# First step of a linear attention in an order of its own, and layer norms by halves of two tiles, in a two-layer kernel on eight cores

## The chip, the cores and the metric

The kernel runs on all 8 cores of one Trainium2 chip. Each core does the whole computation for its own 2 of the 16 sequences, and the cores do not exchange anything. The metric is the device time in microseconds of the slowest core. Engines are named as the profile names them: PE is the matrix engine TensorE (PEld its weight loads), DVE is VectorE, ACT is ScalarE, POOL is GpSimd, and SP is SyncE, which issues the DMA transfers.

## The reference, cut to what matters

```python
x = _layernorm(x + softmax_attention(x, L0))          # 16 heads of 16, causal
x = _layernorm(x + ternary_silu_ffn(x, L0))           # 256 -> 704 -> 256
x = _layernorm(x + gated_delta_attention(x, L1))      # 16 key heads, 32 value heads of 128
x = _layernorm(x + nvfp4_gelu_ffn(x, L1))             # 256 -> 2048 -> 256

# gated delta attention
qkv = silu(causal_conv4(W_qkv @ x))                   # q, k: 16 heads, v: 32 heads
q = l2norm(q) / sqrt(128); k = l2norm(k)
g = -exp(A_log) * softplus(W_a x + dt_bias); beta = sigmoid(W_b x)
state = state * exp(g); delta = (v - state k) * beta
state = state + k delta^T; o = state q                # 256 steps in time
out = W_out (norm_w * rmsnorm(o) * silu(W_z x))
```

x is 16 x 256 x 256 in float32, so a core has 512 rows of 256, kept as X, four tiles of 128 rows. Every layer norm works row by row, so tiles are independent of each other in it.

## The kernel before, in words

Four blocks follow each other: softmax attention, network f0, linear attention, network f1. At the end of a block all engines meet before the next one starts. Inside a block each engine runs its own written-out list of instructions, and semaphores hold an engine until what it reads or overwrites is ready. Nothing is reordered at run time except where an engine waits.

**Networks (gated_ffn).** The hidden dimension is cut into pieces of 128: 6 in f0 (the last of 64) and 16 in f1. For piece i PE makes gate and up (12 matmuls of 512 columns), ACT applies the activation, DVE multiplies, ACT and DVE split the product into a high and a low part, and two pieces later (LAG = 2) `down(i - 2)` adds 12 matmuls of 256 columns into four banks, one for each tile of rows. After the last piece `down` runs for the last two pieces one after the other, all four tiles each. Then come the residual in two halves, and class Norm with tiles=4: four bn_stats, four bn_aggr, one add of epsilon, one power on POOL, four row scalings on DVE. f0 then turns the rows (eight transposes into two banks), ACT keeps the high part and DVE the low part of the turned rows, XH and XL, which the next block's matmuls read. f1 has such a norm at its start too (`before`, on linear attention's result) with its transposes; there POOL also scales f1's first weights, ACT splits them for pieces 0 and 1, and DVE makes their low parts.

**Linear attention.** One step is one key head (two value heads, both sequences). `steps` runs front, then step(n) for n = 0 to 14, then ending. In step n every engine works on several heads at once through `heads_at(n)`: `later` = n + 2, `ahead` = n + 1 (projection, convolution, norms and matrices of the next head), `now` = n (the inverse of a triangular matrix in levels 0 to 6: PE level_left, DVE mask, PE level_right, ACT keep_x and keep_t), `solving` = n - 1 and `output` = n - 2. In step 0 there is nothing to solve or to put out, but the values of head 0 still have to be convolved, and that work is written into the step under `if n == 0`. Banks: YB = 0, XB = 1 and 2 for the levels, WB = 3 for the solve, PB = 4 to 7 for the projections of K, Q, V0, V1. `turn_v` turns the values into banks 6 and 7, which are the banks of the projections of V0 and V1, so the next head's `project` of V0 and V1 waits for `v_kept`, ACT's copy of the turned values. `identities(lv)` fills Y16 of a level with identity matrices on DVE (128 x 1024 in half precision), once for each of the 7 levels. `kqv_low` makes the low part of the next weights on POOL, and frees their buffer for SP's next load. The lines of the profile: L1490 is conv, L1582 mask, L1592 first_t, L1501 scan, L1505 unit_k, L1515 and L1522 matrices, L1614 identities, L1754 project (L1769 in front), L1940 level_left, L1957, L1959 and L1960 level_right, L1826 turn_v, L1216 scale_out, L1268 silu, L1069 kqv_low, L1148 m16, L1138 minus_i, L1097 off_diagonal, L46, L53, L56, L61, L68, L76, L85 and L93 the norm's parts in order, L590 down, L617 gate and up.

The first matmuls of a step n are level_left(n, 0); they wait for m16(n), two instructions on POOL after DVE's first half of matrices(n, 1), which in turn waits for keys(n, 1) on PE.

## Time and profile before

| | us |
|---|---|
| median of 3 runs | 743.22 (741.75 to 743.95) |
| profiled execution, its own time | 742.03 |
| span of its slowest core (core 6) | 739.9 |
| spans of all eight cores | 736.4 to 739.9 |
| softmax attention, and f0 to the end of its tail | 0 to 114.8 |
| linear attention: front | 114.8 to 133.8 |
| step 0, from level_left(0, 0) to level_left(1, 0) | 133.76 to 169.12 |
| step 1 | 169.12 to 198.12 |
| the other 13 steps | 198.12 to 604.16 |
| ending | 604.16 to 654.4 |
| f1, with the norm ahead of it and behind it | 654.4 to 739.9 |

Times inside the execution count from the start of core 6's span. The own time of an execution is that of the slowest core with what lies around its span, here 2.1 us.

### The profile page before, as it was taken

The numbers are of one execution on the slowest core, as the hardware profiler recorded it, in microseconds if no ns is written. First come the engines' busy times: TensorE is split into PE (matmuls) and PEld (weight loads), VectorE is DVE, ScalarE is ACT, GpSimd is POOL, SyncE is SP. The second block draws the span as 40 slices with busy tenths as digits, with TensorE's granted clock in tenths as the row PEclk, the third lists the DMA queues.
The fourth block names the chain that finished last, engine by engine and source line by source line (L and its number), as shares of the span: only waits on it lengthen the run. The fifth ranks groups of instructions, "written<-read, shape, count | busy, mean of one in ns | idle before, by whom it ended". The sixth has DMA issues, their size and how long they took to land. (4 is left out here: it accounts for less than half of the span.)

```text
span 739.9 us, 15953 instructions; the slowest of 8 cores (736.4 to 739.9 us)
## 1 busy us (share of the span) xinstructions
PE 657.2 (89%) x6155; PEld 559.7 (76%) x6155; DVE 537.3 (73%) x964; ACT 436.2 (59%) x994; POOL 386.6 (52%) x395
## 2 busy tenths in 40 slices
PE   6996868768999999999999999999999999759995
PEld 4764655547788878888798887888889788648885
DVE  2694356988797887978879788787887864555554
ACT  2352526446676776767667676676766765335441
POOL 2341513435467666666667666675666554244530
PEclk9998787989999999999999999999999999969998
DMA  7700001412404033040422403224041114800000
GB/s 247 259 2 1 1 0 35 87 29 59 101 1 102 7 95 74 29 101 2 101 33 70 102 1 101 33 70 101 3 101 27 47 30 86 114 0 1 1 1 28
DMA packets 23593, 42.27 MB, mean 57 GB/s; under 512 B 5088, under 2 KB 11872, under 8 KB 22752
## 3 DMA queue, kind: packets, MB, share of 16 engines
q1 hardware_dynamic: 23248, 41.01, 22.9%
q8 instruction: 49, 0.80, 0.4%
q10 hardware_dynamic: 272, 0.26, 0.1%
q14 instruction: 24, 0.20, 0.1%
HBM read 40.64 MB, written 0.62 MB: 56 GB/s over the span
## 5 line engine op out<-in xcount | busy, mean ns | idle before, releaser
L1490 DVE SCALAR_TENSOR_TENSOR conv_out<-delta_banks,taps_head,conv_out 128x510 f32<-128x510 f32 (+2 forms) x192 | 139.7, 740 | 3.1 <-ACT conv_out L1216 0.6
L1582 DVE TENSOR_TENSOR y<-delta_banks,c_level 128x512 f16<-128x512 f32 x112 | 77.8, 694 | 45.9 <-PE delta_banks L1940 45.2
L1515 DVE TENSOR_TENSOR delta_matrices<-delta_banks,decay 128x768 f32<-128x768 f32 x60 | 54.5, 948 | 13.3 <-PE delta_banks L1839 13.3
L1216 ACT ACTIVATE conv_out<-delta_banks,taps_head 128x512 f32<-128x512 f32 x64 | 43.8, 684 | 34.0 <-PE delta_banks L1754 28.3
L1114 POOL TENSOR_TENSOR y_cols_low<-XT,y_cols_high 128x1024 fp32r<-128x1024 f32 x14 | 33.1, 2367 | 54.3 <-ACT y_cols_high L1264 54.3
L1362 ACT ACTIVATE x<-delta_banks 128x512 f16<-128x512 f32 x80 | 47.4, 592 | 22.0 <-PE delta_banks L1960 22.0
L1959 PE MATMUL delta_banks<-y,t 128*128 128x64 f16 x640 | 49.7, 195 | 8.0 <-DVE y L1582 7.8
L1959 PEld LDWEIGHTS delta_banks<-y,t 128*128 128x128 f16 x640 | 41.5, 98 | 20.2 <-DVE y L1582 12.4
L1367 ACT ACTIVATE t<-delta_banks 128x512 f16<-128x512 f32 x80 | 48.1, 602 | 12.0 <-PE delta_banks L1960 12.0
L1754 PE MATMUL delta_banks<-XT_high,w_kqv_high 128*128 128x512 f32 x120 | 52.0, 434 | 0.8 <-ACT v_rows L1308 0.8
L1084 POOL TENSOR_TENSOR qk_squares<-conv_out 128x512 f32<-128x512 f32 x32 | 33.5, 1047 | 31.9 <-ACT conv_out L1268 31.9
L1960 PE MATMUL delta_banks<-t,y 128*128 128x64 f16 x640 | 49.2, 194 | 0.0
L1754 PE MATMUL delta_banks<-XT_high,w_kqv_low 128*128 128x512 f32 x120 | 48.0, 400 | 0.0
L1754 PE MATMUL delta_banks<-XT_low,w_kqv_high 128*128 128x512 f32 x120 | 47.9, 399 | 0.0
L567 POOL TENSOR_TENSOR f_gate_up_weights<-f_values,delta_matrices 128x512 f32<-128x512 fp8e4 x16 | 23.1, 1441 | 40.8 <-DVE f_down_low L549 27.8
L1069 POOL TENSOR_TENSOR w_kqv_low<-w_kqv_head,w_kqv_high 128x1024 fp32r<-128x1024 f32 (+1 forms) x16 | 41.7, 2608 | 5.0 <-ACT w_kqv_high L1224 5.0
L1501 DVE TENSOR_TENSOR_SCAN decay<-decays_spread,decay_seeds 128x256 f32<-128x256 f32 x60 | 43.5, 728 | 0.0
L1268 ACT ACTIVATE conv_out<-conv_out 128x512 f32<-128x512 f32 x64 | 40.3, 630 | 5.1 <-DVE conv_out L1490 3.0
L1960 PEld LDWEIGHTS delta_banks<-t,y 128*128 128x128 f16 x640 | 41.6, 98 | 0.2
L1118 POOL TENSOR_TENSOR o_gain<-o_gain_in,c_mhalf 128x8 f32<-128x8 f32 x14 | 23.2, 1660 | 30.1 <-DVE o_gain_in L1530 30.0
L1899 PE MATMUL delta_banks<-w_out_high,y_cols_high 128*128 128x256 f32 x120 | 35.6, 297 | 2.6 <-DVE y_cols_low L1565 2.6
L1600 DVE TENSOR_TENSOR residual<-delta_banks,v_rows 128x512 fp32r<-128x512 f32 x32 | 22.0, 687 | 21.0 <-PE delta_banks L1982 21.0
(267 smaller groups left out, 2159.6 us busy)
## 6 DMA issues: line engine op xcount, KB each, us to landing
decays_spread<-decay_scratch SPq DMA_DIRECT2D x15, 768.0 KB, 8.0
w_kqv_head<-in_w_in SPq DMA_DIRECT2D x16, 512.0 KB, 9.0
w_z_head<-in_w_in SPq DMA_DIRECT2D x16, 256.0 KB, 6.9
w_out_head<-in_w_out SPq DMA_DIRECT2D x15, 256.0 KB, 8.2
up_words<-in_pg SPq DMA_DIRECT2D x1, 1024.0 KB, 9.6
up_words<-in_pu SPq DMA_DIRECT2D x1, 1024.0 KB, 12.0
up_words<-in_pd SPq DMA_DIRECT2D x1, 1024.0 KB, 14.2
delta_matrices<-in_sg SPq DMA_DIRECT2D x8, 128.0 KB, 6.1
```

The source lines that it names most:

```text
L1069: g.tensor_tensor(wL[:, :, cols], w[:, :, cols], wH[:, :, cols], ALU.subtract).then_inc(s["kqv_low"], 1)
L1216: a.activation(cv[:, ct, :], bank[:, PB[ct], :], ACT.Copy, scale=cw[:, m % 2, ct, 3:4]).then_inc(s["conv_scaled"], 1)
L1268: a.activation(cv[:, ct, :], cv[:, ct, :], ACT.Silu).then_inc(s["silu_done"], 1)
L1362: a.activation(halves(flat(X16), lv, 0), packed(bank[:, XB[0], :], lv), ACT.Copy).then_inc(s["x_kept"], 1)
L1367: a.activation(halves(flat(T16), lv, 1), packed(bank[:, XB[1], :], lv), ACT.Copy).then_inc(s["t_kept"], 1)
L1490: v.scalar_tensor_tensor(acc[:, :, lag:256], raw[:, :, 0:256 - lag], cw[:, m % 2, ct, 3 - lag:4 - lag], acc[:, :, lag:256], ALU.mult, ALU. ...
L1501: v.tensor_tensor_scan(D[:, k, 0:256], aspread[:, k, 0:256] if m else bank[:, SB[k], 0:256], seed[:, k, :], 0.0, ALU.mult, ALU.add).then_i ...
L1515: v.tensor_tensor(MP2[:, m % 3, 2 * b:2 * b + 2, part, :], bank[:, keys_bank(m, b, part), 0:384].unsqueeze(1).to_broadcast([P, 2, 384]), D ...
L1582: v.tensor_tensor(Y16[:, lv, :, :].rearrange("p g (b two s) -> p g b two s", two=2, s=1 << lv)[:, :, :, 0, :], bank[:, YB, :].rearrange("p ...
L1754: ins = t.matmul(bank[:, PB[ct], :], a[:, kk, ct * P:ct * P + P], b[:, kk, :], start=kk == 0 and k == 0, stop=kk == 1 and k == 2)
L1959: t.matmul(packed(bank[:, XB[0], o:o + 64], lv), T16[:, g, blocks[k]], halves(Y, lv, 0), start=True, stop=True)
L1960: last = t.matmul(packed(bank[:, XB[1], o:o + 64], lv), Y, halves(T16[:, g, blocks[k]], lv, 1), start=True, stop=True)
```

## The change

1. A class HalvesNorm does a norm over two halves of two tiles each (tiles 0, 1 and 2, 3; or, `stepped`, tiles 0, 2 and 1, 3), with statistics, power, row scaling, transposes (a pair of banks for each half), high and low parts for each half. It takes the place of Norm(4) at the end of f0 and f1 and at the start of f1. The softmax attention keeps Norm(2).
2. The last two `down` of a network run as: pieces 14 and 15 for tiles 0 and 1, then pieces 14 and 15 for tiles 2 and 3 (4 and 5 in f0). Statistics of a half follow its residual at once.
3. The norm at the start of f1 is made in linear attention: its object is handed over, and half 0 gets its statistics on DVE between the last two additions to X, and its power on POOL at the end of POOL's list.
4. Linear attention's step 0 gets lists of its own, `first_step`, on POOL, ACT, DVE and PE. The values of head 0 are turned into bank WB, one half after the other, so that the projections of V0 and V1 of head 1 wait only for head 0's convolution out of banks 6 and 7.
5. The identities of levels 0 to 4 move to DVE's front, those of levels 5 and 6 to the end of ACT's front. In step 0 `kqv_low(2)` on POOL comes after both `off_diagonal`, and `minus_i(0)` ahead of both squares.

```diff
@@ gated_ffn
-        norm = Norm(ctx, nc, name + "_norm", 4)
+        norm = HalvesNorm(ctx, nc, name + "_norm", False)
-        tail_banks = [bank[:, 0, :], bank[:, 1, :]]
-        before = Norm(ctx, nc, name + "_before", 4) if scaled_by is not None else None
-        before_banks = [bank[:, 4, :], bank[:, 5, :]]
+        tail_banks = [bank[:, k, :] for k in range(4)]
+        before_banks = [bank[:, 4 + k, :] for k in range(4)]
...
                     if i == 0:
-                        before.gpsimd_rstd(nc, pool, c["mhalf"], 0)
-            norm.gpsimd_rstd(nc, pool, c["mhalf"], 0)
+                        before.gpsimd_rstd(nc, pool, c["mhalf"], 1)
+            for u in range(2):
+                norm.gpsimd_rstd(nc, pool, c["mhalf"], u)
...
-            for i in range(IT - LAG, IT):
-                down(i)
+            for half in range(2):
+                for i in range(IT - LAG, IT):
+                    down(i, (2 * half, 2 * half + 1))
...
-                before.vector_stats(nc, dve, X, 0)
-                before.vector_var(nc, dve, 0)
-                before.vector_rows(nc, dve, X, 0)
-                for i in range(2):
-                    rest_of_weights(dve, v, i)
-                before.vector_low(nc, dve, before_banks, XH, XL, 0)
+                before.vector_stats(nc, dve, X, 1)
+                before.vector_var(nc, dve, 1)
+                for u in range(2):
+                    before.vector_rows(nc, dve, X, u)
+                rest_of_weights(dve, v, 0)
+                for u in range(2):
+                    before.vector_low(nc, dve, before_banks, XH, XL, u)
+                rest_of_weights(dve, v, 1)
...
-            dve.wait_ge(s["res"], 2)
-            norm.vector_stats(nc, dve, X, 0)
-            norm.vector_var(nc, dve, 0)
-            norm.vector_rows(nc, dve, X, 0)
+                dve.wait_ge(s["res"], half + 1)
+                norm.vector_stats(nc, dve, X, half)
+                norm.vector_var(nc, dve, half)
+            for u in range(2):
+                norm.vector_rows(nc, dve, X, u)
@@ linear_attention, banks
+        def turned_bank(m, half):
+            return 6 + half if m else WB
@@ POOL
+            def first_step():
+                seeds(1)
+                minus_i(0)
+                for which in range(2):
+                    square(1, which)
+                rnorm(1)
+                for b in range(2):
+                    off_diagonal(1, b)
+                kqv_low(2)
+                keep_left(0)
+                m16(1)
+                z_low(0)
...
                 wo_low(last)
+                after.gpsimd_rstd(nc, pool, c["mhalf"], 0)
@@ ACT, the end of front
                 kq_high(1)
+                for lv in (5, 6):
+                    a.activation(Y16[:, lv, :, :].rearrange("p g (k t) -> p (g k) t", k=4), c["ident16"][:, :].unsqueeze(1).to_broadcast([P, 8, P]), ACT.Copy)
+
+            def first_step():
+                scale_out(0, V1)
+                kqv_high(1)
+                keep_y(0)
+                keep_first_sums(1)
+                scale_out(1, K)
+                first_norms(1)
+                scale_out(1, Q)
+                silu(0, V0)
+                keep_x(0, 1)
+                keep_t(0, 1)
+                silu(0, V1)
+                keep_x(0, 2)
+                silu(1, K)
+                keep_t(0, 2)
+                keep_v(0, 0)
+                keep_x(0, 3)
+                keep_t(0, 3)
+                silu(1, Q)
+                keep_v(0, 1)
+                scale_out(1, V0)
+                keep_t(0, 4)
+                keep_x(0, 4)
+                scale_out(1, V1)
+                keep_sums(1)
+                norms(1)
+                keep_x(0, 5)
+                keep_t(0, 5)
+                kqv_high(2)
+                silu(1, V0)
+                z_high(0)
+                keep_whole(0, 6)
+                silu(1, V1)
+                for half in range(2):
+                    keep_v(1, half)
@@ DVE
             def front():
+                identities(0)
                 dve.wait_ge(s["kq_high"], 1)
                 v.tensor_tensor(wL[:, :, 0:256], w[:, :, 0:256], wH[:, :, 0:256], ALU.subtract).then_inc(s["kq_low"], 1)
+                identities(1)
...
-                identities(0)
+                identities(2)
...
+                identities(3)
                 for k in range(3):
                     scan(0, k)
...
-                identities(1)
                 first_matrices(0, 1)
+                identities(4)
+
+            def first_step():
+                mask(0, 0)
+                first_t(0)
+                first_matrices(1, 1)
+                mask(0, 1)
+                for ct in (V0, V1):
+                    for lag in (1, 2, 3):
+                        conv(0, ct, lag)
+                mask(0, 2)
+                for lag in (1, 2, 3):
+                    conv(1, K, lag)
+                mask(0, 3)
+                for lag in (1, 2, 3):
+                    conv(1, Q, lag)
+                mask(0, 4)
+                for lag in (1, 2, 3):
+                    conv(1, V0, lag)
+                mask(0, 5)
+                scan(1, 0)
+                scan(1, 1)
+                unit_k(1)
+                scan(1, 2)
+                mask(0, 6)
+                scan(1, 3)
+                conv(1, V1, 1)
+                matrices(1, 0)
+                conv(1, V1, 2)
+                conv(1, V1, 3)
+                matrices(1, 1)
...
                 add_half(last, 0)
+                dve.wait_ge(s["added"], N * 2 - 1)
+                after.vector_stats(nc, dve, X, 0)
+                after.vector_var(nc, dve, 0)
                 add_half(last, 1)
@@ PE, project
+                elif m == 1:
+                    pe.wait_ge(s["conv_done"], ct + 1)
                 else:
                     pe.wait_ge(s["v_kept"], m * 2 - (1 if ct == V0 else 0))
@@ PE
+            def first_step():
+                level_left(0, 0)
+                first_sums(1)
+                project(1, K)
+                level_left(0, 1)
+                turn_first_sums(1)
+                project(1, Q)
+                level_right(0, 1)
+                project(1, V0)
+                level_left(0, 2)
+                project(1, V1)
+                level_right(0, 2)
+                turn_v(0, 0)
+                level_left(0, 3)
+                level_right(0, 3)
+                turn_v(0, 1)
+                level_left(0, 4)
+                level_right(0, 4)
+                sums(1)
+                level_left(0, 5)
+                turn_sums(1)
+                level_right(0, 5)
+                level_left(0, 6)
+                rk_cast(1)
+                keys(1, 0)
+                level_right(0, 6)
+                keys(1, 1)
+                for half in range(2):
+                    turn_v(1, half)
```

## Rows read from the trace of the kernel before

**Rows 1.** The page: engines over the span, then 40 equal slices of it.
```profile
PE 657.2 (89%) x6155; PEld 559.7 (76%) x6155; DVE 537.3 (73%) x964; ACT 436.2 (59%) x994; POOL 386.6 (52%) x395
...
PEclk9998787989999999999999999999999999969998
```

**Rows 2.** Windows by stage: length, busy per engine, granted clock, DMA share, GB/s.
```profile
133.76:169.12 35.36, 22.91 (x222) 17.36 (x221) 30.48 (x41) 19.15 (x37) 13.16 (x16) 0.86 0.33 73
169.12:198.12 29.00, 26.33 (x283) 22.45 (x283) 23.38 (x34) 20.93 (x52) 13.15 (x16) 1.00 0.25 51
198.12:604.16 406.04, 387.48 (x4082) 340.62 (x4083) 336.98 (x508) 288.43 (x687) 262.99 (x261) 1.00 0.24 58
```

**Rows 3.** Timeline of DVE in step 0: start, duration, instruction.
```profile
141.34 0.75 DVE L1614 COPY y<-ident 128x1024 f16<-128x1024 f16 x2
142.01 4.52 DVE L1490 SCALAR_TENSOR_TENSOR conv_out<-delta_banks,taps_head,conv_out 128x510 f32<-128x510 f32 x6
146.45 2.44 DVE L1614 COPY y<-ident 128x1024 f16<-128x1024 f16 x3
...
154.18 2.83 DVE L1501 TENSOR_TENSOR_SCAN decay<-decays_spread,decay_seeds 128x256 f32<-128x256 f32 x1
...
157.52 0.68 DVE L1501 TENSOR_TENSOR_SCAN decay<-decays_spread,decay_seeds 128x256 f32<-128x256 f32 x1
...
166.72 1.82 DVE L1515 TENSOR_TENSOR delta_matrices<-delta_banks,decay 128x768 f32<-128x768 f32 x2 [0.85 <-PE delta_banks L1839]
```

**Rows 4.** Timeline of POOL in the same step.
```profile
154.12 2.35 POOL L1069 TENSOR_TENSOR w_kqv_low<-w_kqv_head,w_kqv_high 128x1024 fp32r<-128x1024 f32 x1
...
167.83 1.23 POOL L1148 TENSOR_SCALAR_AFFINE_SELECT m<-delta_matrices 128x512 f16<-128x512 f32 x2 [1.46 <-DVE delta_matrices L1515]
```

**Rows 5.** Timeline of PE in the same step.
```profile
142.15 1.09 PE L1826 MATMUL delta_banks<-c_ident,conv_out 128*128 128x128 f32 x8 [2.23 <-ACT conv_out L1268]
...
150.20 0.20 PE L1959 MATMUL delta_banks<-y,t 128*128 128x64 f16 x1 [1.53 <-DVE y L1582]
...
157.66 0.24 PE L1959 MATMUL delta_banks<-y,t 128*128 128x64 f16 x1 [2.52 <-DVE y L1582]
```

**Rows 6.** Windows inside step 0, columns as in rows 2.
```profile
142.15:147.00 4.85, 4.02 (x15) 3.23 (x16) 4.71 (x7) 3.59 (x7) 0.98 (x1) 0.65 0.22 56
147.00:157.20 10.20, 5.25 (x76) 3.43 (x75) 10.13 (x13) 6.64 (x13) 6.14 (x6) 1.00 0.00 0
157.20:164.10 6.90, 5.22 (x48) 4.48 (x48) 4.38 (x7) 1.10 (x3) 1.23 (x2) 0.51 0.16 26
```

**Rows 7.** Timeline of SP: the issue of head 3's weights.
```profile
161.16 0.55 SPq L1017 DMA_DIRECT2D w_kqv_head<-in_w_in  x1
```

**Rows 8.** The page: DMA issues, size and median time to landing.
```profile
w_kqv_head<-in_w_in SPq DMA_DIRECT2D x16, 512.0 KB, 9.0
```

**Rows 9.** Timeline of DVE in the tail of f0.
```profile
104.19 0.69 DVE L702 TENSOR_TENSOR f_down_scaled<-f_banks,f_ds 128x512 f32<-128x512 f32 x1 [1.55 <-PE f_banks L590]
...
113.22 1.29 DVE L93 TENSOR_TENSOR XT_low<-f_banks,XT_high 128x512 fp32r<-128x512 f32 x2 [1.73 <-ACT XT_high L85]
```

**Rows 10.** Timeline of DVE in the softmax attention's norm of two tiles.
```profile
71.50 0.73 DVE L68 TENSOR_SCALAR X<-X,sa_norm_mean_var,sa_norm_rstd 128x256 f32<-128x256 f32 x2 [0.82 <-POOL sa_norm_rstd L61]
73.60 0.76 DVE L93 TENSOR_TENSOR XT_low<-sa_banks,XT_high 128x256 fp32r<-128x256 f32 x2 [1.37 <-ACT XT_high L85]
```

**Rows 11.** Chain that ended last, in order of time, at the start of f1.
```profile
657.62 1.18 DVE X L68
```

**Rows 12.** Timeline of ACT and PE at the start of f1.
```profile
659.86 0.40 ACT L639 ACTIVATE f_down_high<-f_down_weights 128x256 fp32r<-128x256 f32 x1
...
661.09 1.09 ACT L85 ACTIVATE XT_high<-f_banks 128x512 fp32r<-128x512 f32 x2 [0.82 <-PE f_banks L76]
```

**Rows 13.** Timeline of DVE in the tail of f1.
```profile
731.19 1.41 DVE L707 SCALAR_TENSOR_TENSOR X<-f_banks,X 128x512 f32<-128x512 f32 x2 [1.42 <-PE f_banks L590]
732.63 1.41 DVE L46 BATCH_NORM_STATS2 f_norm_stats<-X 128x6 f32<-128x256 f32 x4
```

More of the change, by code:

```diff
@@ L583, in _, with down @@
             t = nc.tensor
-            def down(i):
+            def down(i, tiles=range(4)):
                 m = sizes[i]
                 pe.wait_ge(s["h_low"], i + 1)
-                for tt in range(4):
+                for tt in tiles:
                     for k, (a, b) in enumerate(((hH, dH), (hH, dL), (hL, dH))):
@@ L661, in _ @@
             if out is None:
-                norm.scalar(nc, act, tail_banks, None, XH, 0)
+                for u in range(2):
+                    norm.scalar(nc, act, tail_banks, XH, u)
         @block.vector
@@ L986, in heads_at, with steps @@
             return of(n + 2), of(n + 1), of(n), of(n - 1), of(n - 2)
-        def steps(front, step, ending):
+        def steps(front, first_step, step, ending):
             front()
-            for n in range(N - 1):
+            first_step()
+            for n in range(1, N - 1):
                 step(n)
@@ L1200, in ending @@
                 wo_low(last)
-            steps(front, step, ending)
+                after.gpsimd_rstd(nc, pool, c["mhalf"], 0)
+            steps(front, first_step, step, ending)
         @block.scalar
@@ L1474, in ending @@
                     y_high_half(last, t)
-            steps(front, step, ending)
+            steps(front, first_step, step, ending)
         @block.vector
@@ L1731, in ending @@
                 add_half(last, 0)
+                dve.wait_ge(s["added"], N * 2 - 1)
+                after.vector_stats(nc, dve, X, 0)
+                after.vector_var(nc, dve, 0)
                 add_half(last, 1)
-            steps(front, step, ending)
+            steps(front, first_step, step, ending)
         @block.tensor
@@ L2056, in step @@
                 solving(first, 0)
-                if n == 0:
-                    turn_first_sums(1)
                 ahead(project, Q)
                 now(level_right, 1)
-                if n == 0:
-                    for half in range(2):
-                        turn_v(0, half)
                 solving(residual, 0)
@@ L2153, in ending @@
                     out_half(last, h)
-            steps(front, step, ending)
+            steps(front, first_step, step, ending)
 def program(nc, a, out, NB=16, NH=16):
```

116 lines of the change are left out of this document (76 added, 40 removed).

## The prediction

> **What bounds the kernel now.** I read the page first. PE is busy for 89% of the span and its granted clock is near full almost everywhere [rows 1]. Then I cut the span into stages. The 13 steps from 198.12 on take 406.04 / 13 = 31.2 us each, with PE busy for 387.48 of 406.04: there PE is the bound, and this change adds and removes nothing. Step 0 takes 35.36 us, longer than step 1 with 29.00 us, although it has neither a solve nor an output. PE works for 22.91 us of it and DVE for 30.48 us [rows 2], so the first thing to see is that DVE's list sets step 0. DVE's timeline shows where it goes: five identity copies of 0.75 + 2.44 = 3.19 us, and one scan that takes 2.83 us where its like takes 0.68 us [rows 3]. POOL's `kqv_low(2)` runs from 154.12 for 2.35 us beside that scan [rows 4]. PE waits for DVE at 150.20 (1.53 us) and 157.66 (2.52 us), and at 142.15 (2.23 us) for silu of V1, behind DVE's convolutions [rows 5]. The other places touched are the three norms around the networks. There a chain DVE, POOL, DVE, PE, ACT, DVE runs with nothing beside it [rows 9 to 13].
>
> **Step 0, worked out on the axis of the trace before.** The lists are followed with durations from rows: conv 4.52 / 6 = 0.75 us each [rows 3]; mask, scan, unit_k and first_t 0.6 to 0.7 us start to start; half a matrices pair 0.9 us; ACT's copies of a bank 0.5 us start to start, silu 0.55.
>
> Up to level_left(0, 1) at 136.17 nothing changes. mask(0, 1) starts at 136.6 instead of 138.53, as conv V0 no longer stands ahead of it. level_right(0, 1) follows project Q at 138.3. conv V0 runs 137.3 to 139.5, conv V1 to 141.75. The projection of V0 no longer waits for turned values: it starts at 139.55, that of V1 at 141.8, ending at 143.2. silu V0, keep_x and keep_t go by 141.15, mask(0, 2) by 142.4, so level_right(0, 2) starts at 143.2, where before it started at 150.20 [rows 5]: 7.0 us earlier.
>
> From there DVE is the line to follow: conv K to 144.6, mask 3 to 145.5, conv Q to 147.75, mask 4 to 148.4. Then it waits 1.0 us for scale_out(1, V0), because ACT has silu Q and half of the values ahead of it. conv V0 to 151.65, mask 5 to 152.3, two scans to 153.6. Then 0.85 us of waiting for rk_cast(1), which hangs on sums, norms and the power (each behind level 5 on PE and ACT). unit_k, scan, mask 6, scan to 156.85, one conv to 157.6, matrices(1, 0) to 159.35. keys(1, 1) on PE starts then and takes 1.4 us at full clock, two convs fill that time, and the first half of matrices(1, 1) ends at 161.8. Before, that pair started at 166.72 [rows 3]. m16 is 1.23 us [rows 4] with 0.15 us ahead of it and 0.06 behind, so level_left(1, 0) starts at 163.2 instead of 169.12: **5.9 us** less. Of this 3.19 us are the copies and 2.15 us the stretched scan (2.83 - 0.68); the rest is less waiting. I take **5.5 us**, as each handover in so dense a list can lose a little. Both ends: 2.7 us if the clock falls (first rival), 6.5 us if the waits of 1.0 and 0.85 us shrink.
>
> Covers: the two copies on ACT (about 1.06 us each, like ACT's 128 x 1024 weight copy) lie in a wait of 4.59 us on ACT before 133.84. The copies now in DVE's front lie in its waits of 0.96, 1.08, 1.07 and 0.73 us and cost nothing; uncovered each would be 0.42 us. For the one ahead of the first scan the cover is thin: POOL writes the seeds until 126.91, which the scan wants anyway. A copy beside POOL took 2.44 / 3 = 0.81 us [rows 3], which still fits from 125.99. A page goes further: in the Trainium skill, SBUF — State Buffer, section "SBUF: two separate sides", DVE in such a mode and POOL hold the shared ports for a whole instruction and the other blocks. By that the copy would end at 127.3 and give back about 0.35 us; the 2.83 us scan agrees with the rule, the 0.81 us copies only in part. `kqv_low(2)` now ends at about 159.9, beside convs and matrices, which read PSUM and are not stretched in any row. Moving it delays SP: head 3's weights went out at 161.16 [rows 7], now at 159.9, although everything else is 5.9 us earlier. With 9.0 us [rows 8] they land at 168.9. ACT wants them 8.9 us into step 1 (178.0 before, 172.1 now), so 3.2 us of slack remain.
>
> **Tail of f0.** Splitting `down` makes piece 5 of tiles 0 and 1 wait for the last low part (102.64 + 0.06), so the first half ends at 103.6, not 104.15, and the second 0.2 us later than before. DVE then runs: residual 1.42, statistics, mean and epsilon of two tiles 1.3 us, to 106.3; POOL's power of half 0 lies under the second half's residual and statistics, which end at 108.95. Power 1.01 to 110.06, two rows to 110.8. From the rows' start to the end of the low parts the two-tile norm of softmax attention takes 73.60 + 0.76 - 71.50 = 2.86 us [rows 10]. That gives 110.09 + 2.86 = 112.95 against 113.22 + 1.29 = 114.51 [rows 9]: **1.6 us** less. Ends 1.0 and 2.0.
>
> **Start of f1.** Half 0's statistics (1.2 us) stand on DVE between the last two additions and push the last one from 653.46 to 653.8. POOL's power of half 0 ends at 654.86, so the block ends 0.7 us later and f1 starts at 655.17 instead of 654.46. Half 1: statistics to 656.4, but POOL scales weights until 656.9, power to 657.9, against 657.59. First row 1.18 us, as it did beside POOL [rows 11], second 0.43. PE has turned all by 660.5. What is late next is ACT: its split of piece 1 ended at 660.26 [rows 12] and now ends at 660.6, and behind it stand four copies of 256 columns, 1.2 us, ending at 661.85. Before, two copies ended at 662.18 [rows 12]. **0.3 us** less; ends +0.6 (worse) and 0.8 (better).
>
> **Tail of f1.** The same split: `down_half` 1 at 730.7 instead of 731.19 [rows 13], the second 0.3 us later, unused slack. Residual, statistics and epsilon of both halves end at 734.65, power 1.01, so rows of half 1 start at 735.75 as before, but they are two instead of four: 2 x 0.33 = **0.65 us** less before the last store. Ends 0.3 and 0.8.
>
> **Sum.** 5.5 + 1.6 + 0.3 + 0.65 = 8.05 us. The profiled execution has 742.03 us of its own, so 734.0; its like on the median of the runs, 743.22, is 735.2. I forecast 735.2 us.
>
> **Rivals.**
>
> *The clock falls in step 0.* Its granted clock was 0.65 from 142.15 on and 0.51 from 157.2 to 164.1, and 1.00 from 147 to 157.2 with PE busy for 5.25 of 10.2 us [rows 6]. Both falls came while PE stood in a wait of over 2 us [rows 5]. The new list is more like the stretch that kept 1.00: PE is busy for about 6.3 of the 11.3 us from 143.8 on, and no wait is longer than about 1.0 us. That speaks against a fall. If it falls, a level_left takes 0.2 us more, a level_right 0.4, keys 1.3, and level_left(1, 0) starts at 165.3 to 166.4: 2.7 to 3.8 us gained instead of 5.9. Total about 5 us, 738.2. A page supports it (the Trainium skill, TensorE: Matmul & The Clock Gate, section "HAM oscillation — how this bites in real kernels": short bursts with waits between them run at the low clock).
>
> *Step 1 gives the time back.* Head 3's weights, freed later by `kqv_low(2)`, miss their use by more than the 3.2 us of slack; or the start of f1 costs its 0.6 us. A landing of 15 us instead of 9 would cost 2.8 us. It would also leave 5 us, 738. For all of step 0's gain to go it would have to be 18 us; no load inside the steps is near that. What remains then is the norms' 2.5 us, 740.7.
>
> *Slower than before.* One mechanism: PE at half clock not for 7 us but through step 0 and most of step 1. A full PE stretch at half clock loses 0.5 us per us, so it decides from about (8 + 2.2) / 0.5 = 20 us of low clock; through all of step 1 it is 735.2 + 3 + 29 x 0.5 = about 753 us. In the trace a dense stretch brings the clock back within some 4 us (144.07 to 147), so this is unlikely.
>
> **How the numbers follow.** All parts about as worked out, 6.5 to 9.5 us gained: 0.63. Clock or a late load halves step 0's gain, 3.5 to 6.5 us: 0.24. Gain below 3.5 us: 0.07. Slower: 0.03. More than 9.5 us: 0.03. The range 732.5 to 739.5 holds the first two cases and one us of scatter; the likeliest case alone is 733.5 to 736.8. About 0.3% (2.2 us) is what a measurement of this kernel can tell from no change. Faster by more than that: 0.90; within it: 0.07; slower: 0.03.
>
> **What would show each step.** Step 0 (level_left lv 0 to the next) at 29.5 us, five copies of L1614 all in the front, the scan at 0.68 us, level_right(0, 2) some 9.4 us behind level_left(0, 0), and no stretch at half clock. XT_low of f0 about 1.6 us earlier; f1's first gate matmul about 7.4 us behind the end of the last addition, with ACT and not PE as its releaser; four rows of L68 ahead of the last store, in two pairs. I would be wrong if step 0 lasted over 32 us or step 1 grew beyond 29.0 us.

## The result and the profile after

The changed kernel takes 735.94 us (median of 4 runs, 734.42 to 747.06) against 743.59 us (4 runs) for the kernel before: ratio 0.9899, 95% interval 0.9865 to 0.9933, faster by about 7.6 us. The forecast was 735.2 us. The total came out; its parts did not. In one of the four runs of each kernel, and in the profiled runs of `fill_step` and `kqv_early` below, a core was disturbed and ran longer at a lower granted clock; the medians are of all runs, the ratios and intervals of undisturbed runs alone. This is the page of the changed kernel, its slowest core, then the granted clock in 40 slices; [rows 1] is its like of before.

```profile
span 732.7 us, 15968 instructions; the slowest of 8 cores (729.6 to 732.7 us)
...
PE 658.6 (90%) x6155; PEld 559.8 (76%) x6155; DVE 535.7 (73%) x969; ACT 438.1 (60%) x1000; POOL 386.6 (53%) x398
...
PEclk9998898969999999999999999999999999969998
```

The windows of its stages follow (columns as in [rows 2]): step 0, step 1, and 13 steps behind them.

```profile
130.64:163.83 33.19, 23.84 (x222) 17.77 (x221) 25.73 (x37) 19.38 (x37) 12.89 (x16) 0.79 0.35 76
163.83:192.80 28.97, 26.32 (x283) 22.45 (x284) 23.37 (x34) 20.82 (x51) 13.14 (x16) 1.00 0.24 59
192.80:599.00 406.20, 387.76 (x4092) 341.06 (x4093) 336.96 (x509) 288.81 (x689) 263.10 (x261) 1.00 0.22 57
```

Against [rows 2], DVE lost 4.75 us of work in step 0 (30.48 to 25.73: the five copies and the stretched scan), and step 0 only 2.2 us of its length. The clock is the first suspect: 0.79 over the stage, where before it was 0.86. Cut inside the step (columns the same), against [rows 6]; the last two windows show where the fall lies:

```profile
130.64:140.18 9.54, 8.58 (x71) 5.94 (x71) 8.92 (x14) 5.91 (x11) 4.03 (x6) 1.00 0.51 99
140.18:144.50 4.32, 2.96 (x57) 2.46 (x56) 3.68 (x6) 3.63 (x7) 1.04 (x1) 1.00 0.24 61
144.50:148.50 4.00, 1.79 (x36) 0.98 (x33) 2.77 (x5) 3.55 (x8) 1.04 (x1) 0.92 0.00 0
148.50:163.20 14.70, 10.52 (x62) 8.38 (x62) 10.31 (x15) 5.91 (x12) 6.15 (x7) 0.56 0.36 82
...
140.18:147.85 7.67, 4.51 (x89) 3.36 (x88) 5.83 (x9) 6.60 (x13) 2.08 (x2) 1.00 0.13 34
147.90:161.40 13.50, 9.69 (x60) 7.65 (x57) 9.12 (x14) 5.25 (x11) 5.49 (x5) 0.50 0.31 66
```

From 147.9 to 161.5, that is from 17.2 us into the step to 2.3 us before its end, PE runs at half clock (1.2 GHz). Before, the same happened in two shorter pieces. PE's timeline of the same step shows that no long wait precedes the fall. Its first line is the wait of 0.97 us, the longest ahead of the fall. Its last line is level_left of step 1, held up by DVE and then POOL, who were held up by PE's slow `rk_cast` and `keys`:

```profile
145.53 0.20 PE L2117 MATMUL delta_banks<-y,t 128*128 128x64 f16 x1 [0.97 <-DVE y L1712]
...
151.33 0.61 PE L2098 MATMUL delta_banks<-x,m 128*128 128x64 f16 x8 [0.69 <-ACT x L1465]
...
153.63 1.22 PE L1996 MATMUL delta_banks<-k_unit 128*128 128x256 f32 x2 [0.78 <-DVE k_unit L1635]
...
163.83 0.35 PE L2098 MATMUL delta_banks<-ident,m 128*128 128x64 f16 x6 [1.42 <-POOL m L1235]
```

DVE's timeline follows, with four waits (1.16, 2.16, 0.61 and 1.58 us) for which 1.0, 0.85, 0 and 0 us were forecast. Then comes POOL's: its low part no longer has a scan beside it.

```profile
146.64 2.31 DVE L1620 SCALAR_TENSOR_TENSOR conv_out<-delta_banks,taps_head,conv_out 128x510 f32<-128x510 f32 x3 [1.16 <-ACT conv_out L1319]
...
152.88 0.69 DVE L1635 TENSOR_TENSOR k_unit<-delta_banks,conv_out 128x512 f32<-128x512 f32 x1 [2.16 <-PE delta_banks L1972]
153.49 0.68 DVE L1631 TENSOR_TENSOR_SCAN decay<-decays_spread,decay_seeds 128x256 f32<-128x256 f32 x1
...
156.60 1.82 DVE L1645 TENSOR_TENSOR delta_matrices<-delta_banks,decay 128x768 f32<-128x768 f32 x2 [0.61 <-PE delta_banks L1997]
...
161.44 1.82 DVE L1645 TENSOR_TENSOR delta_matrices<-delta_banks,decay 128x768 f32<-128x768 f32 x2 [1.58 <-PE delta_banks L1997]
```

```profile
156.00 2.35 POOL L1156 TENSOR_TENSOR w_kqv_low<-w_kqv_head,w_kqv_high 128x1024 fp32r<-128x1024 f32 x1
...
162.54 1.23 POOL L1235 TENSOR_SCALAR_AFFINE_SELECT m<-delta_matrices 128x512 f16<-128x512 f32 x2 [3.64 <-DVE delta_matrices L1645]
```

The norms went better than forecast. DVE in the tail of f0 (against [rows 9]) and in that of f1 (against [rows 13]): the statistics of a half stand behind its residual, and the last rows wait 0.27 us for POOL where the norm of four tiles waited over 1 us.

```profile
101.65 0.69 DVE L783 TENSOR_TENSOR f_down_scaled<-f_banks,f_ds 128x512 f32<-128x512 f32 x1 [1.07 <-PE f_banks L664]
...
107.84 0.73 DVE L145 TENSOR_SCALAR X<-X,f_norm_mean_var,f_norm_rstd 128x256 f32<-128x256 f32 x2 [0.27 <-POOL f_norm_rstd L138]
...
109.88 0.76 DVE L166 TENSOR_TENSOR XT_low<-f_banks,XT_high 128x256 fp32r<-128x256 f32 x2 [0.25 <-ACT XT_high L160]
...
724.31 0.69 DVE L788 SCALAR_TENSOR_TENSOR X<-f_banks,X 128x512 f32<-128x512 f32 x1 [1.07 <-PE f_banks L664]
...
729.05 0.73 DVE L145 TENSOR_SCALAR X<-X,f_norm_mean_var,f_norm_rstd 128x256 f32<-128x256 f32 x2 [0.27 <-POOL f_norm_rstd L138]
```

POOL's powers of two columns in the tail of f0, one for each half:

```profile
104.42 0.69 POOL L138 TENSOR_TENSOR f_norm_rstd<-f_norm_var_eps,c_mhalf 128x2 f32<-128x2 f32 x1 [10.36 <-DVE f_norm_var_eps L132]
107.01 0.79 POOL L138 TENSOR_TENSOR f_norm_rstd<-f_norm_var_eps,c_mhalf 128x2 f32<-128x2 f32 x1 [1.89 <-DVE f_norm_var_eps L132]
```

ACT at the start of f1 (against [rows 12]): the four copies take 1.19 us as forecast, and stand right behind its split of piece 1.

```profile
654.00 0.40 ACT L716 ACTIVATE f_down_high<-f_down_weights 128x256 fp32r<-128x256 f32 x1
654.31 1.19 ACT L160 ACTIVATE XT_high<-f_banks 128x256 fp32r<-128x256 f32 x4
```

To compare stages I take medians over the eight cores of one profiled execution of each kernel, worked out from the starts of the first matmul of each stage in each core's trace (us; "front" is from linear attention's first matmul to step 0, "start of f1" from the last addition to X to the first gate matmul, the tails begin with the last `down` matmul):

```
                        tail f0  front  step 0 (clock)       step 1  start f1  f1 matmuls  tail f1
before                    9.96   18.93  35.35 (0.81-0.86)     28.99    8.08      69.90      7.82
changed                   7.53   19.48  33.18 (0.79)          28.96    6.94      70.13      6.59
norms alone               7.53   19.25  35.35                 28.96    6.73      69.94      6.57
step alone                9.96   19.05  32.31                 29.93    8.08      70.28      7.82
```

So step 0 gave 2.17 us and not 5.5. The networks' ends gave 2.43, 1.14 and 1.23 us; 0.24 and 0.23 us of it go back into the matmuls ahead of the two tails (the split `down`), and 0.55 us into the front. With 0.3 us gained in the steps and 0.2 us lost in the ending the stages sum to 6.1 us. The remaining 1.5 us of the measured 7.6 lie where nothing was changed: f0 starts 74.97 us into the span in the median before and 73.36 us after. With the norms alone it is 74.52, with the step alone 75.43, though all four have the same list up to there, so the 1.5 us are scatter that fell on the right side.

### The profile page after: what moved, and what is told of

Its sections match the earlier page's. It is cut to its first block and busy times, and to the rows that moved or that the text cites. A ratio compares the mean times of both kernels' runs of the same rounds, so it can differ in the third digit from the quotient of the medians.

```text
span 732.7 us, 15968 instructions; the slowest of 8 cores (729.6 to 732.7 us)
## 1 busy us (share of the span) xinstructions
PE 658.6 (90%) x6155; PEld 559.8 (76%) x6155; DVE 535.7 (73%) x969; ACT 438.1 (60%) x1000; POOL 386.6 (53%) x398
## 5 line engine op out<-in xcount | busy, mean ns | idle before, releaser
L1465 ACT ACTIVATE x<-delta_banks 128x512 f16<-128x512 f32 x80 | 47.4, 592 | 19.6 <-PE delta_banks L2118 19.6
L1910 PE MATMUL delta_banks<-XT_high,w_kqv_low 128*128 128x512 f32 x120 | 47.4, 395 | 0.0
L1910 PE MATMUL delta_banks<-XT_low,w_kqv_high 128*128 128x512 f32 x120 | 47.4, 395 | 0.0
L1631 DVE TENSOR_TENSOR_SCAN decay<-decays_spread,decay_seeds 128x256 f32<-128x256 f32 x60 | 41.3, 690 | 0.0
```

Of the source, the lines that this page charges most:

```text
L1465: a.activation(halves(flat(X16), lv, 0), packed(bank[:, XB[0], :], lv), ACT.Copy).then_inc(s["x_kept"], 1)
L1631: v.tensor_tensor_scan(D[:, k, 0:256], aspread[:, k, 0:256] if m else bank[:, SB[k], 0:256], seed[:, k, :], 0.0, ALU.mult, ALU.add).then_i ...
L1910: ins = t.matmul(bank[:, PB[ct], :], a[:, kk, ct * P:ct * P + P], b[:, kk, :], start=kk == 0 and k == 0, stop=kk == 1 and k == 2)
```

## The experiments

My theory after the result: the order written out for step 0 is sound, but its PE work is thinner, and the clock falls in it; at a held clock it would give what was forecast. Rivals: the order itself loses, or the gain went into some wait that the trace does not name. To hold the clock, the experiments add "unread matmuls": matmuls whose results nobody reads (identity times a tile that is ready, into a bank that the next real matmul overwrites). A kernel with them does this extra work and leaves nothing out. Such a kernel tells two things: what a stage takes at full clock, plus what the unread matmuls themselves cost where they stand on the path.

**Apart: the norms, the step.** One kernel has the changed `gated_ffn` with the old `linear_attention`, the other the reverse.

```diff
 norms_only:  linear_attention as before (+ the handed-over statistics of f1's half 0)
 step_only:   gated_ffn as before; first_step, WB, identities and kqv_low as changed
```

> The changed kernel without its step 0: the three norms by halves and the split down products alone. Tail of f0 7.5 us (9.96 before), start of f1 6.9 (8.08), tail of f1 6.6 (7.82), step 0 35.4 as before. Sum of the three 4.8 us, less 0.2 us of a later end of the down products each: about 4.3 to 4.8 us below before, ratio 0.994. As predicted it would be 2.55 us, ratio 0.9966.

> The changed kernel without its norms: networks and the hand-over as before, only linear attention's front and step 0 changed. Both theories of the sum agree that parts add: stage by stage, step 0 lasts 33.2 us as in the changed kernel (35.35 before), the tail of f0 10.0, the start of f1 8.1 and the tail of f1 7.8 us as before. If the clock's phase rather than the lists sets the front (18.93 before, 19.48 changed, medians over the cores), the front here goes by what stands ahead of it and is nearer to 18.9 than to 19.5. Time: 2.2 us below before, ratio 0.997. Rival: the norms shifted the clock's phase into step 0, and without them step 0 holds the full clock and lasts about 30 us: ratio 0.993.

Norms alone: 0.9943 [0.9927, 0.9960], 4.2 us, as expected. Step alone: 0.9989 [0.9963, 1.0016], 0.8 us, not told from nothing, where 2.2 us were expected. Step 0 got 3.0 us shorter there (32.31 us, expected 33.2), but in four cores step 1 took 30.9 us instead of 29.0. This is one of them (columns as above):

```profile
135.91:168.72 32.81, 23.88 (x222) 17.88 (x221) 25.74 (x37) 19.36 (x37) 12.54 (x16) 0.80 0.41 81
168.72:199.58 30.86, 28.20 (x282) 23.87 (x283) 23.54 (x34) 20.84 (x52) 13.05 (x16) 0.93 0.22 49
```

The low clock reaches over the stage's end. In these four cores it lasts from 19.9 to 37.0 us behind the start of step 0, 4.1 us into step 1; in the other four it lasts 6.8 or 10.3 us and ends inside step 0, which takes 31.45 to 31.84 us. So step 0 alone does not show what the clock costs: steps 0 and 1 have to be added.

**The clock.** The changed kernel with 24 unread matmuls in PE's waits of step 0, and the old step with 38.

```diff
+            def keep_clock(to, count):
+                for _ in range(count):
+                    t.matmul(bank[:, to, :], c["ident16"][:, :], Y16[:, 0, 0, :], start=True, stop=True)
...
                 level_left(0, 4)
+                keep_clock(XB[0], 4)
                 level_right(0, 4)
+                keep_clock(YB, 2)
```

> The changed kernel with 24 extra matmuls of 512 half-precision columns in step 0, put where TensorE waits, into banks whose readers are done (their results are overwritten unread; they are work that the reference does not have). Theory clock: the clock stays at full through step 0, step 0 falls from 33.2 to 29.5 to 31 us, ratio to before about 0.987. Rival, the hand schedule of the lists was too short whatever the clock: the full clock is held, but step 0 stays at 32.5 us or more. A loss of up to 0.2 us per stuffed wait is in both.

> The kernel with the norms alone and step 0 as before, with 38 extra matmuls where TensorE waits in it. Theory: VectorE's 30.48 us of work set the old step 0 and the clock only adds to it, so it falls from 35.35 to between 31.5 and 33.5 us with full clock. Then the new order is worth 1 to 3 us at a held clock. Rival, the old step 0 was slow through the clock too and the new order is worth nothing: 30.5 us or less, as fill_step.

With the matmuls step 0 takes 30.50 us in every core, clock 1.00, ratio of the whole 0.9870 [0.9850, 0.9890]. The old step with its matmuls takes 33.42 us at clock 1.00 (0.9867 [0.9785, 0.9949]). Both lie in the ranges expected. The step windows of the two:

```profile
144.82:175.32 30.50, 24.91 (x245) 15.99 (x245) 25.65 (x37) 18.99 (x37) 12.51 (x16) 1.00 0.28 77
```

```profile
133.36:166.77 33.41, 27.50 (x259) 17.49 (x259) 30.28 (x41) 18.90 (x37) 13.13 (x16) 1.00 0.29 73
```

So the clock costs the changed step 2.7 us or more, and the old one 1.9 us or more, since unread matmuls can cost time themselves.

**POOL's low part.** `kqv_low(2)` back ahead of both `off_diagonal`:

```diff
                 rnorm(1)
+                kqv_low(2)
                 for b in range(2):
                     off_diagonal(1, b)
-                kqv_low(2)
```

> The changed kernel with the low part of head 2's weights on GpSimd back ahead of the two products off_diagonal. Theory of the ports: this 2.35 us instruction now runs beside whatever VectorE does from about 20.5 us into step 0; if that is a scan from SBUF, the scan takes up to 2.8 us instead of 0.68, and off_diagonal, matrices and step 0 come 1 to 2 us later (34 to 35 us). Rival: that wait lies beside TensorE's slow stretch anyway and step 0 stays within 0.5 us of 33.2.

Step 0 takes 33.61 us instead of 33.18 (medians), 0.9906 [0.9873, 0.9939] in all. In core 0 the scan and the low part lie side by side again, first DVE's timeline, then POOL's:

```profile
152.41 2.19 DVE L1631 TENSOR_TENSOR_SCAN decay<-decays_spread,decay_seeds 128x256 f32<-128x256 f32 x1
```

```profile
151.71 2.35 POOL L1156 TENSOR_TENSOR w_kqv_low<-w_kqv_head,w_kqv_high 128x1024 fp32r<-128x1024 f32 x1 [2.05 <-ACT w_kqv_high L1327]
```

The scan ends 0.54 us behind the low part (154.60 and 154.06), exactly as far as in [rows 3, 4] (157.01 and 156.47): it does most of its 0.68 us of work once POOL is done. On this list 1.5 us of stretch cost 0.4 us of step by the medians, less than the 1 to 2 us expected. The medians mix different falls of the clock, though. Where it fell 18.9 to 19.0 us into the step and came back at 32.6 us in both kernels (two cores of the changed one, three of this), 33.18 us became 34.00, 0.8 us more; and in the four cores at 33.6 us the low clock ran on into step 1, which took 30.5 us instead of 28.96.

**The copies.** The identity copies of levels 2 to 6 back on DVE inside the step of the kernel with 24 unread matmuls; and, the other way, the old order and the old bank with only copies and `kqv_low(2)` moved, on top of the norms.

```diff
 ident_back_fill:
                 mask(0, 1)
+                for lv in (2, 3):
+                    identities(lv)
...
                 mask(0, 3)
+                for lv in (4, 5, 6):
+                    identities(lv)
 copies_only: norms_only with the identities as in the changed kernel, and in its step(0)
-                later(kqv_low)
                 output(wo_low)
                 ahead(off_diagonal, 0)
                 output(y_low)
                 ahead(off_diagonal, 1)
+                later(kqv_low)
```

> fill_step (the changed kernel with the clock held by extra matmuls in step 0) with the five identity copies of levels 2 to 6 back on VectorE inside step 0, the other two as before. Theory, VectorE's list sets step 0 once the clock holds: the copies' 2.1 to 3.2 us come back, step 0 at 32.6 to 33.6 us against 30.50. Rival, waits on ScalarE and TensorE absorb them: at most 31.3 us.

> The kernel with the norms alone, and of the step-0 change only the copies moved to the fronts and the weights' low part moved behind off_diagonal; step 0's order and the bank of the turned values as before. No extra matmuls. Work taken from VectorE is 3.19 + 2.15 us, so as predicted step 0 would be 35.35 - 5.3 = 30 us. Clock theory: TensorE's waits change places and the slow stretch stays, step 0 at 32 to 34 us, with no more than 1 us between it and the changed kernel's 33.2.

The copies back in the new order cost 2.8 us: 33.27 us against 30.50 in the four cores that kept a clock of 1.00 (33.63 to 35.08 in those that did not; 0.9880 [0.9838, 0.9922]). That is as expected. And the old order without them takes 31.67 us (30.75 to 32.56), 1.5 us *less* than the changed step (32.80 to 33.20), with no unread matmul; 734.52 us in all, 0.9847 [0.9792, 0.9902]. The two kernels' intervals overlap, so this difference is shown for the step and not for the total. It fits neither expectation (30 us by the prediction, 32 to 34 by my theory of the clock): the reordering, which was to be the heart of the change, loses here. One core's window:

```profile
132.59:164.25 31.66, 22.26 (x221) 16.75 (x221) 25.60 (x37) 19.14 (x37) 12.56 (x16) 0.89 0.42 87
```

DVE's work is that of the changed step (25.60 and 25.73), the clock 0.89 against 0.79. How much the order loses hangs on where the clock falls: with the old norms (above) or with unread matmuls in the networks (below) the new order takes 31.45 to 31.84 us in four cores each and 32.8 to 33.2 in the others.

**Old and new order, both at full clock.** The old order with the copies gone and 27 unread matmuls; then the new order with fewer unread matmuls where they might stand on unit_k's path.

```diff
 lean_fill_all, against the filled changed step:
                 sums(1)
-                keep_clock(YB, 1)
                 level_left(0, 5)
-                keep_clock(XB[0], 1)
                 turn_sums(1)
-                keep_clock(XB[0], 1)
+                keep_clock(XB[0], 3)
...
                 level_left(0, 6)
-                keep_clock(XB[0], 2)
                 rk_cast(1)
```

> The step of before in its old order and with its old bank, the norms of the changed kernel, the identity copies and POOL's low part of head 2's weights at their new places, and 27 matmuls that nobody reads in PE's waits of step 0. Theory A: at a held clock the new order and the bank bring nothing; the copies bring all. Old order with the copies in place was 33.42 us and new order with the copies in place 33.27 us, new order with the copies gone 30.50, so this one takes 33.42 - 2.8 = 30.6 us in step 0 (30.3 to 31.0) at a granted clock of 1.00, and about 0.986 to 0.988 of before in all. Rival B: the new order is what lets DVE use the freed time (values turned into another bank take a wait of 2.2 us off PE): step 0 then stays at 31.5 us or more at a clock of 1.00.

> The changed kernel's own order with unread matmuls in step 0 and at the networks' norms, as in the fastest kernel of that order, but with four of those of step 0 taken away that may themselves lie on the path of unit_k: one between the row sums and their turning, one behind level 5's left half, two behind level 6's left half; two are added behind the turned sums, where PE waits for mask 5. The old order with the copies moved took 29.82 us in step 0 at a clock of 1.00, the changed order 30.50. Theory A: the 0.68 us belong to the changed order itself (unit_k's norm comes later in its list): step 0 stays at 30.3 to 30.5 at a clock of 1.00. Rival B: they belong to the unread matmuls that stood ahead of it: step 0 is 29.8 to 30.0, and the two orders are worth the same at a held clock. If the clock falls without them, step 0 is over 31 us with a granted clock under 0.95, and the question stays open.

```profile
132.75:162.57 29.82, 24.97 (x248) 16.51 (x248) 25.53 (x37) 18.90 (x37) 12.56 (x16) 1.00 0.33 84
```

```profile
132.25:162.34 30.09, 24.43 (x242) 15.84 (x243) 25.65 (x37) 19.06 (x37) 12.70 (x16) 1.00 0.32 72
```

The old order takes 29.82 us in all cores (0.9872 [0.9854, 0.9891] in all), the new one 30.10 us in all. My expectation for the first, 30.6, was too high, and neither theory of the second holds whole: 0.40 of the 0.68 us between the orders belonged to my own unread matmuls, 0.28 us to the order, or to matmuls still left in it. At full clock the new order and the bank are worth nothing that shows, or cost a little. The order and the bank were not measured one without the other.

**Everywhere, and the networks alone.** Unread matmuls also ahead of and between the transposes at the networks' norms.

```diff
             if out is None:
-                for u in range(2):
+                for u, count in enumerate((14, 2)):
+                    keep_clock(2, count)
                     norm.tensor(nc, pe, X, tail_banks, c["ident"], u, odd_even)
+                keep_clock(4, 5)
```

> fill_step with further extra matmuls in the tail of f0 and at the start of f1, between the transposes, into free banks. If the half clock at the start of linear attention (0.84 to 0.91 over the front) and of f1 costs time, the front falls from 18.4 to 19.6 us to about 17.5 and f1 from its first matmul to its last product by 1.2 to 1.6 us (69.7 to 68.3); tail of f0 and start of f1 keep 7.53 and 6.73 us or lose up to 0.3. Ratio to before 0.983. Rival, the front is set by the chain of decays and projections on other engines: only f1 gains, ratio 0.985.

> As the kernel above, with unread matmuls also ahead of and between the transposes of the norms around the networks. If the parts add: step 0 at 30.6 us and the rest as in the fastest kernel so far, so 729.0 us at the medians, within 0.5 us of it. If rival B holds it is 1 us or more slower than that one.

> The changed kernel with unread matmuls at the norms around the networks alone (14, 2 and 5 at the tail of the first network, 8, 4 and 4 at the start of the last), none in step 0. The version with them everywhere gained 1.5 us in the gate and up matmuls of the last network, 1.0 us in linear attention's front and 0.35 us in the first network's tail over the one with them in step 0 alone. If those gains come from the clock at these places, they stand here too: front 18.0 us, last network's matmuls 68.2 us, and step 0 as in the changed kernel, 33.2 us; in all 0.5% less than the changed kernel, about 732. If a clock that is up early in the front also carries step 0 over its thin stretch, step 0 is 31.5 or less. If they hang on step 0's matmuls, front and last network stay at 19.5 and 70.1 us.

```
                   median   ratio to before            tail f0  front  step 0  f1 matmuls
fill_nets          731.75   0.9857 [0.9835, 0.9879]     7.18    17.96  32.51     68.21
fill_all           728.99   0.9770 [0.9715, 0.9825]     7.18    17.97  30.49     68.22
lean_fill_all      730.60   0.9859 [0.9804, 0.9915]     7.18    17.96  30.10     68.21
copies_fill_all    729.14   0.9820 [0.9808, 0.9833]     7.18    17.96  29.83     68.22
```

The gains stand where the matmuls are put. In the networks alone they shorten the first network's tail and the last network's matmuls in all cores and the front in all but one, and leave step 0 at 33.19 us (four cores, clock 0.74 to 0.79) or 31.83 us (four cores, clock 0.84). All three kernels with step 0 filled are faster than the kernel before, with ratios of 0.986 to 0.977; the intervals of `fill_all` and `copies_fill_all` also lie below that of the changed kernel (0.9865 to 0.9933), that of `lean_fill_all` overlaps it. `copies_fill_all` was expected at 729.0 us in all and 30.6 us in step 0, and took 729.14 and 29.83. The three were not run side by side, so their order is not told. That 0.67 us of step between `fill_all` and `copies_fill_all` do not show in the total is no surprise, as the ending of linear attention scatters from 47.4 to 50.9 us from core to core.

## Why the prediction was right in the sum and wrong in its steps

**Step 0: wrong.** The step that failed is the judgement on the first rival, "That speaks against a fall". The clock fell 17.2 us into the step and stayed at half for 13.7 us. The term was 5.5 us and measured 2.17: worse than the rival's own 2.7 to 3.8, for level_left(1, 0) came at 133.76 + 33.18 = 166.9 on the axis of before, beyond its 166.4. The list worked out was sound as long as the clock held: level_right(0, 2) at 143.3 on that axis (143.2 forecast), the wait for `scale_out(1, V0)` 1.16 us (1.0). Behind the fall unit_k came at 156.0 instead of 154.45, and the step's end 3.7 us late. At a held clock the order takes 30.10 us, 5.25 us less than before: that is the term of 5.5. Both of my reasons against a fall were readings of [rows 5, 6], and both failed. PE's waits on the new list were at most 0.97 us before the fall, as forecast; and PE was busy for 4.51 of the 7.67 us ahead of it, a share of 0.59, near the forecast one (6.3 of 11.3) and above the 0.51 of the stretch of [rows 6] that kept its clock. Neither the longest wait nor the mean share told where the clock would fall. The first reason was also misread: of the two falls before, only the second came in a wait of over 2 us. The first came 1.4 us after such a wait had ended, with PE at work again, as a window of the kernel before shows (columns as in [rows 2]; the clock is 0.50 from 143.6 to 146.9):

```profile
142.15:143.50 1.35, 1.09 (x8) 0.85 (x8) 1.31 (x2) 0.66 (x2) 0.00 (x0) 1.00 0.27 30
```

The section of the Trainium skill that I had cited for the rival (TensorE: Matmul & The Clock Gate, "HAM oscillation — how this bites in real kernels") describes short bursts of matmuls with waits of several us between them that run at the low clock. The outcome here agrees (clock 0.50 from 147.9 to 161.4), though no wait ahead of the fall was over 0.97 us.

**Where the 5.9 us come from: wrong in the attribution.** The forecast gave 3.19 us to the copies and 2.15 to the scan, the rest to less waiting. The runs at full clock take them apart: the clock 35.35 - 33.42 = 1.93 us, copies and `kqv_low(2)` 33.42 - 29.82 = 3.60 us, order and bank 29.82 - 30.10 = -0.28 us; sum 5.25. These parts are good to some tenths of a us, as the three filled kernels carry 38, 27 and 22 unread matmuls and four of them were seen to cost 0.40 us. Without unread matmuls: 35.35 - 31.67 = 3.68 us from copies and low part, 31.67 - 33.18 = -1.51 us from order and bank. The wait of 2.23 us for silu [rows 5] that the order removes was real, but it did not set the end: at full clock DVE's last pair of matrices starts 27.4 us into the step in the old order and 27.7 us in the new. How the 3.60 us divide between the copies and the low part is not shown in the old order; in the new one the copies alone cost 2.8 us.

**The scan and POOL: right.** The scan takes 0.68 us behind the move, and 2.19 us when the low part is put back beside it. The copies on ACT are 1.99 us for two (1.06 each forecast). Only one copy in DVE's front was stretched, to 0.87 us from 0.42. It starts while a POOL instruction is running and ends 0.27 us behind it (DVE's line, then POOL's):

```profile
129.99 0.87 DVE L1744 COPY y<-ident 128x1024 f16<-128x1024 f16 x1
```

```profile
129.36 1.23 POOL L1235 TENSOR_SCALAR_AFFINE_SELECT m<-delta_matrices 128x512 f16<-128x512 f32 x2 [0.40 <-DVE delta_matrices L1652]
```

A copy of `ident_back_fill` that started 0.09 us behind a POOL instruction of 1.04 us took 1.24 us and again ended 0.28 us behind it, and copies that start first take 0.42 us whatever POOL then does. Each of the three copies of 0.81 us on the trace before starts inside a POOL instruction too and ends 0.28 us behind its end. So the rule of the Trainium skill (SBUF — State Buffer, "SBUF: two separate sides"), that one instruction holds the shared ports to its end while the other blocks, agrees with the copies as with the scan, and the prediction was wrong that the copies bear it out only in part. The 0.35 us that it could have cost did not come: the copy ahead of the first scan started ahead of POOL's instruction and took 0.42 us, and the scans then waited 1.45 us for the seeds.

**Tail of f0: too small.** 1.6 us forecast; 9.96 - 7.53 = 2.43 less 0.24 for the longer matmuls, 2.2. The first half's residual starts 1.77 us ahead of PE's last matmul and not 1.4; the power of two columns takes 0.69 to 0.79 us where I priced 1.01.

**Start of f1: too small.** 0.3 us forecast, 1.14 less some 0.27 for the later last addition. Here too the power is shorter (0.79 us, against 1.01), and with it ACT's split of piece 1, which stands behind it through POOL's scaling, ends 5.8 us behind the last addition (6.1 forecast). ACT is what sets the end, as forecast.

**Tail of f1: too small.** 0.65 us forecast, 1.23 less 0.23. Half of the rows, as forecast, and 0.22 us of power and 0.36 us of earlier statistics that I had set at nothing.

**The front: "nothing" was forecast, and that may well be right.** In the profiled execution it is 0.55 us longer (0.32 with the norms alone). But two experiments with the very same front take 18.94 us (`fill_step`) and 18.90 (`kqv_early`) in the median, as before (18.93). In each of them some cores take 18.3 to 18.5 us and the others 19.3 to 19.7, and the changed kernel's execution had six cores of the longer kind. With unread matmuls ahead of it the front takes 17.96 us, so of the changed kernel's 19.48 us 1.5 us are the low clock in which it starts. The front of before was not measured at full clock.

**Step 1: right in seven of eight cores.** It took 28.96 us; head 3's weights were issued at 158.38 and cost no wait. But in core 7, and in four cores with the step alone, step 1 took 30.9 us at a clock of 0.93: there the time was given back, though by the clock and not by the weights.

So the sum was met by luck, because errors were opposed: 3.3 us too much in step 0 and 0.55 in the front, against 1.5 us too little in the norms, 0.3 us in the steps, and 1.5 us of scatter in a stage that nobody had touched. Without that scatter the gain would have been about 6 us, in the case of a fallen clock and not in the likeliest one. Two numbers of the forecast also do not fit its own cases: a gain of 2.2 to 3.5 us was counted as no change to be told, though 2.2 us can be told, and the case of the fallen clock ends at 743.22 - 3.5 = 739.7 us, just outside the range.

## What to carry to other kernels

Move first, and time alone, the work that does not belong to the step (copies of constants, a low part that stretches a scan): here it was the whole gain of the step at full clock, and the order written around it was worth nothing or lost up to 1.5 us. An order that thins out a stretch of matmuls is to be forecast at both clocks, and some matmuls that nobody reads, put into its waits, can be worth more than the order (24 of them took 2.7 us off step 0 here). When the low clock can run on past a stage, count the next stage with it. A sum that comes out proves none of its terms, so run the halves of a change by themselves.

## What the runs showed of the hardware that was not expected

The granted clock fell to half with every PE wait at 0.97 us or less and PE busy for 59% of the 7.7 us ahead. In the same place 24 matmuls of 128 x 512 (0.22 us for each further one of a group) held it at 1.00 in all eight cores.

With one and the same list the clock falls at different places and stays low for different times. In the kernel with unread matmuls at the networks alone, four cores had it low for 13.7 to 17.1 us and took 33.2 us in step 0, the other four for 10.3 us and took 31.8. In the changed kernel the low clock lasted 3.1 us into the front of core 2 (114.05 to 117.18) and 6.2 us into that of core 3 (110.95 to 117.17), and the fronts took 18.34 and 19.69 us.

POOL can be the one that is held up, too. In the changed kernel's step 0 the power over 128 x 4 elements took 1.04 us in the three cores where it started ahead of DVE's scan, and 1.42 us in the five where it started 0.09 us behind it. The scan took 0.68 us in all eight, so a power that had started did not hold it up as the low part does. Without such a neighbour a power on POOL takes 0.69 to 0.79 us over 128 x 2 elements, 1.01 to 1.04 over 128 x 4 and, by the mean on the profile's page, 1.66 over 128 x 8; I had priced two columns like four.
